# A factor sum over 12,500 binary fields: the bits of W in front of the left rows, one load for both, and plain loads of 4 and 8 chunks

## The chip, the cores and the metric

One core of one Trainium2 chip runs the kernel. The metric is the device time of one execution in microseconds; the median of three runs stands for a kernel.

## What is computed

`x0` is a matrix of zeros and ones (1024 rows of the batch, 12,500 fields, int32), `W` has 16 factors for each field (12,500 x 16, float32).

```python
m = (x0 > 0).astype(W.dtype)          # 1024 x 12500
s = m @ W                             # 1024 x 16
q = m @ jnp.sum(W * W, axis=-1)       # 1024
y = 0.5 * (jnp.sum(s * s, axis=-1) - q)
```

## The kernel before

The host lays the transposed x out so that partition p holds 97 consecutive fields ("chunks") of 1024 int32 each, the batch along the free dimension. The 84 fields that are left over (12,500 - 97 x 128) stand ahead of the chunks as 768 columns, packed onto all partitions: the "left rows". The last 21 chunks are split into their first seven batch tiles (`x_trunk`) and the eighth (`x_last`). W is a second input tensor, laid out as 99 blocks of 16 floats on each partition: 1584 columns, 792 KB in all.

VectorE first turns W into three bf16 parts and minus half of the sum of squares into three more (11 small steps, lines 165 to 185; the last one lets TensorE start). Then it makes 0/1 masks in bf16 (line 188): one of the left rows, then one of each pair of chunks into a ring of two buffers. TensorE multiplies each batch tile's mask with the 51 columns of the parts (line 269), and adds up in PSUM over all chunks. VectorE closes with a few steps, and SP stores 4 KB.

All of x is read from HBM once, as int32. Three ways lead into SBUF:

- SP's queue: W (line 114), then the plain loads (line 118), which keep int32. `PLAIN_LOADS = [8, 4]`: the first brings the left rows and 8 chunks (4480 KB), the second 4 chunks (2048 KB). A plain load has its own semaphore, `plain_loaded[n]`.
- POOL's queue, converting to bf16 on the way (so that half as many bytes are written as read): POOL waits for `plain_loaded[0]` (line 133), then issues 14 chunks into each of the two `x_half` buffers; load 3 and 4 (line 139) wait until VectorE has masked the buffer's last contents.
- After the third such wait, POOL issues everything that is left at once: 8 chunks into `x_half` (line 129), five loads of `x_trunk` (line 147), four of `x_last` (line 153).

VectorE takes the data in the same order: prep, mask of the left rows, six pairs of the plain loads, 28 pairs of the four `x_half` loads, four of the block, then trunk and last. It can run two pairs ahead of TensorE (`mask_used`).

Of the kernel before, what the change touches and what calls it, by code (L numbers as in the profile page):

```python
# [7 lines left out]
ALU = mybir.AluOpType  # L8
AX_X = mybir.AxisListType.X
F32 = mybir.dt.float32  # L10
BF16 = mybir.dt.bfloat16
I32 = mybir.dt.int32

P = 128
BATCH = 1024
# [5 lines left out]

CHUNKS = 97
TAIL = 21
MAIN = CHUNKS - TAIL
LEFT_ROWS = (64, 32)
LEFT = sum(BATCH * rows // P for rows in LEFT_ROWS)
ALL_CHUNKS = CHUNKS + len(LEFT_ROWS)
TRUNK_TILES = TILES - 1  # L30
TRUNK = TRUNK_TILES * P
# [1 line left out]

PLAIN_LOADS = [8, 4]
PLAIN = sum(PLAIN_LOADS)
HALF = 14
TURNS = 2
# [2 lines left out]
PAIR = 2  # L42
# [8 lines left out]
LAST_LOADS = [10, 6, 3, 2]  # L51


def build(nc: bass.Bass, x: bass.AP, W: bass.AP, out: bass.AP):

    FACTORS = W.shape[2]
    COLS = FACTORS + 1
    assert MAIN == PLAIN + 2 * TURNS * HALF + sum(k for _, _, k in BLOCKS) and PAIRS % RING == 0
    assert TRUNK_PAIRS % RING == 0 and sum(TRUNK_LOADS) == sum(LAST_LOADS) == TRUNK_PAIRS * PAIR + 1 == TAIL

    with ExitStack() as ctx:  # L61
        def sb(name, shape, dt):
            return ctx.enter_context(nc.sbuf_tensor(name, shape, dt))

        def sem(name):
            return ctx.enter_context(nc.semaphore(name))

        x_plain = sb("x_plain", [P, LEFT + PLAIN * BATCH], I32)
        x_half = [sb(f"x_half{h}", [P, HALF * BATCH], BF16) for h in range(2)]
        masks = sb("masks", [P, RING, PAIR * BATCH], BF16)  # L70
        x_trunk = sb("x_trunk", [P, TAIL * TRUNK], BF16)
        x_last = sb("x_last", [P, TAIL * P], BF16)
        mask_last = sb("mask_last", [P, TAIL * P], BF16)
        mask_left = sb("mask_left", [P, LEFT], BF16)
        w = sb("w", [P, ALL_CHUNKS, FACTORS], F32)
        w_rest = sb("w_rest", [P, ALL_CHUNKS, FACTORS], F32)
        w_sq = sb("w_sq", [P, ALL_CHUNKS, FACTORS], F32)
        q = sb("q", [P, ALL_CHUNKS], F32)
        q_half = sb("q_half", [P, ALL_CHUNKS], F32)
        q_rest = sb("q_rest", [P, ALL_CHUNKS], F32)  # L80
        wq_parts = sb("wq_parts", [P, ALL_CHUNKS, PARTS, COLS], BF16)
        sums = sb("sums", [P, TILES, COLS], F32)
        halves = sb("halves", [P, FACTORS], F32)
        y = sb("y", [P, TILES], F32)

        acc = ctx.enter_context(nc.psum_tensor("acc", [P, TILES, 512], F32))

        w_loaded = sem("w_loaded")
        plain_loaded = [sem(f"plain_loaded{n}") for n in range(len(PLAIN_LOADS))]
        half_loaded = [sem(f"half_loaded{h}") for h in range(2)]  # L90
        block_loaded = [sem(f"block_loaded{n}") for n in range(len(BLOCKS))]
# [2 lines left out]
        prep_done = sem("prep_done")  # L94
        left_ready = sem("left_ready")
# [11 lines left out]
        def block_start(n):  # L107
            return PLAIN + 2 * TURNS * HALF + sum(k for _, _, k in BLOCKS[:n])
# [2 lines left out]

        @block.sync
        def _(sp):
            sp.dma_start(w[:, :, :], W).then_inc(w_loaded, 16)  # L114
            a, end = 0, LEFT
            for n, k in enumerate(PLAIN_LOADS):
                end += k * BATCH
                sp.dma_start(x_plain[:, a:end], x[:, a:end]).then_inc(plain_loaded[n], 16)
                a = end
            sp.wait_ge(close_done, CLOSE_STEPS)  # L120
            sp.dma_start(out, y[:, :]).then_inc(out_stored, 16)
            sp.wait_ge(out_stored, 16)

        @block.gpsimd
        def _(pool):
            def load_block(n):
                h, c, k = BLOCKS[n]
                at = LEFT + block_start(n) * BATCH
                pool.dma_start(x_half[h][:, c * BATCH:(c + k) * BATCH],  # L129
                             x[:, at:at + k * BATCH]).then_inc(block_loaded[n], 16)  # L130


            pool.wait_ge(plain_loaded[0], 16)
            for b in range(2 * TURNS):
                if b >= 2:

                    pool.wait_ge(mask_ready, PLAIN_PAIRS + (b - 1) * HALF_PAIRS)
                at = LEFT + (PLAIN + b * HALF) * BATCH
                pool.dma_start(x_half[b % 2][:, :], x[:, at:at + HALF * BATCH]).then_inc(half_loaded[b % 2], 16)  # L139


            pool.wait_ge(mask_ready, PLAIN_PAIRS + (2 * TURNS - 1) * HALF_PAIRS)
            load_block(0)
            c = 0
            for n, k in enumerate(TRUNK_LOADS):
                at = LEFT + MAIN * BATCH + c * TRUNK
                pool.dma_start(x_trunk[:, c * TRUNK:(c + k) * TRUNK],  # L147
                               x[:, at:at + k * TRUNK]).then_inc(trunk_loaded[n], 16)
                c += k
            c = 0  # L150
            for n, k in enumerate(LAST_LOADS):
                at = LEFT + MAIN * BATCH + TAIL * TRUNK + c * P
                pool.dma_start(x_last[:, c * P:(c + k) * P], x[:, at:at + k * P]).then_inc(last_loaded[n], 16)  # L153
                c += k

        @block.vector
        def _(dve):

            def w_part(t):
                return wq_parts[:, :, t, 0:FACTORS]  # L160

            def q_part(t):
                return wq_parts[:, :, t, FACTORS]

            dve.wait_ge(w_loaded, 16)
            nc.vector.tensor_copy(w_part(0), w[:, :, :]).then_inc(prep_done, 1)  # L166
            nc.vector.tensor_tensor(w_sq[:, :, :], w[:, :, :], w[:, :, :], ALU.mult).then_inc(prep_done, 1)  # L167
            dve.wait_ge(prep_done, 1)
            nc.vector.tensor_tensor(w_rest[:, :, :], w[:, :, :], w_part(0), ALU.subtract).then_inc(prep_done, 1)  # L169
            dve.wait_ge(prep_done, 3)  # L170
            nc.vector.tensor_copy(w_part(1), w_rest[:, :, :]).then_inc(prep_done, 1)  # L171
            dve.wait_ge(prep_done, 4)
# [14 lines left out]
            def make_mask(dst, src):  # L187
                return nc.vector.tensor_scalar(dst, src, 0.0, None, ALU.is_gt)  # L188
# [2 lines left out]
                src = x_half[h][:, c * BATCH:(c + PAIR) * BATCH]  # L191
                make_mask(masks[:, slot, :], src).then_inc(mask_ready, 1)

            dve.wait_ge(plain_loaded[0], 16)
            make_mask(mask_left[:, :], x_plain[:, 0:LEFT]).then_inc(left_ready, 1)

            k = 0
            for n, count in enumerate(PLAIN_LOADS):
                dve.wait_ge(plain_loaded[n], 16)
                for _ in range(count // PAIR):  # L200
                    a = LEFT + k * PAIR * BATCH
                    dve.wait_ge(mask_used, k + 1)
                    make_mask(masks[:, k % RING, :], x_plain[:, a:a + PAIR * BATCH]).then_inc(mask_ready, 1)
                    k += 1

            with dve.Fori(0, TURNS, 1) as turn:
                for h in range(2):
                    dve.wait_ge(half_loaded[h], (turn + 1) * 16)
                    for n in range(HALF_PAIRS):
                        k = h * HALF_PAIRS + n  # L210
# [4 lines left out]
            for b, (h, c, count) in enumerate(BLOCKS):  # L215
                dve.wait_ge(block_loaded[b], 16)
                for n in range(count // PAIR):
                    k = block_start(b) // PAIR + n
# [3 lines left out]
            c = 0  # L222
            for n, count in enumerate(TRUNK_LOADS):
                dve.wait_ge(trunk_loaded[n], 16)
                while count:
                    k = min(PAIR, count)
# [11 lines left out]
            def add_parts(j, k):  # L238
                return nc.vector.tensor_reduce(  # L239
                    sums[:, j:j + k, :],  # L240
                    acc[:, j:j + k, 0:PARTS * COLS].rearrange("p j (t f) -> p j f t", t=PARTS),
                    AX_X, ALU.add)
# [12 lines left out]
            for n in range(1, len(LAST_LOADS)):  # L255
# [6 lines left out]
            nc.vector.tensor_tensor_reduce(out=halves[:, :], in0=last, in1=last, scale=0.5,  # L262
                                           scalar=sums[:, TRUNK_TILES, FACTORS:COLS], op0=ALU.mult, op1=ALU.add,
                                           accum_out=y[:, TRUNK_TILES:TILES]).then_inc(close_done, 1)

        @block.tensor
        def _(pe):
            def product(j, mask, weights, start=False, stop=False):
                return nc.tensor.matmul(acc[:, j, 0:PARTS * COLS], mask, weights,  # L269
                                        start=start, stop=stop, skip_group_check=True)  # L270

            def weights_of(chunk):
                return wq_parts[:, bass.ds(chunk, 1), :, :].rearrange("p c t f -> p (c t f)")
# [4 lines left out]
            for n, rows in enumerate(LEFT_ROWS):  # L278
                share = BATCH * rows // P
                for j in range(TILES):  # L280
                    g, a = j * P // share, at + j * P % share
                    last = product(j, mask_left[g * rows:(g + 1) * rows, a:a + P],
                                   wq_parts[g * rows:(g + 1) * rows, CHUNKS + n, :, :].rearrange("p t f -> p (t f)"),
                                   start=n == 0)
# [13 lines left out]
            def trunk_products(slot, c, weights, stop=False):  # L298
                for j in range(TRUNK_TILES):
                    a = c * TRUNK + j * P  # L300
                    last = product(j, masks[:, slot, a:a + P], weights, stop=stop)
                return last
# [7 lines left out]
            pe.wait_ge(mask_ready, PAIRS + TRUNK_PAIRS + 1)  # L310
            trunk_products(TRUNK_PAIRS % RING, 0, weights_of(CHUNKS - 1), stop=True).then_inc(acc_done, 1)

# [46 lines left out]
```

## Time and profile before

| | us |
|---|---|
| median of 3 runs (lowest, highest) | 129.26 (129.11, 129.28) |
| the profiled execution | 129.02 |
| its span, first to last instruction | 127.1 |
| VectorE busy | 50.7 |
| TensorE busy | 38.2 |
| POOL busy | 7.8 |

The profile is of one execution on this core. The span is 1.92 us shorter than the time of the same execution. The granted clock of TensorE is 0.718 of full speed in the mean. The page says how long each engine computes, how busy the 16 DMA engines are, and which chain of work ended last. GB/s on the page are bytes written; a converting load writes half of what it reads.

### The profile page before, as it was taken

How to read it: one execution, taken by the hardware profiler on the slowest of the kernel's cores; microseconds unless marked ns; L12 is line 12 of the kernel's file. 1: busy time of each engine (PE TensorE's matmuls, PEld its weight loads, DVE VectorE, ACT ScalarE, POOL GpSimd, SP SyncE). 2: the span in 40 equal slices, each digit the busy share in tenths (PEclk: the TensorE clock that was granted, in tenths of full speed). 3: DMA queues.
4: the chain of work that ended last, by engine and by line, in shares of the span. 5: the costliest groups of instructions: out<-in, count | busy, mean ns of one | idle time of the engine just before them, and what ended most of it. 6: DMA issues, size and time to landing. Idle time of an engine off the chain costs nothing.

```text
span 127.1 us, 1939 instructions
## 1 busy us (share of the span) xinstructions
PE 38.2 (30%) x792; PEld 32.9 (26%) x792; DVE 50.7 (40%) x71; POOL 7.8 (6%) x18
## 2 busy tenths in 40 slices
PE   0000015740008600058100284000970810815552
PEld 0000014630008500057100273000850800705441
DVE  0399979910017500068000482001751601532572
POOL 0000040000000100000100006900000000000000
PEclk9999999999999965557755559555586555555555
DMA  4999799797979797979797979697899999999980
GB/s 110 507 395 496 341 438 334 171 262 171 280 153 280 153 280 153 280 153 280 153 280 153 280 153 289 144 280 148 191 248 204 217 217 191 217 213 205 209 150 1
DMA packets 2594, 29.81 MB, mean 235 GB/s; under 512 B 416, under 2 KB 928, under 8 KB 1440
## 3 DMA queue, kind: packets, MB, share of 16 engines
q0 software_dynamic: 2016, 22.28, 82.9%
q1 hardware_dynamic: 576, 7.50, 14.3%
q8 instruction: 1, 0.02, 0.0%
q14 instruction: 1, 0.01, 0.0%
HBM read 52.06 MB, written 0.00 MB: 410 GB/s over the span
## 4 chain that ended last, share of the span: by engine, by line
DMA 82%; DVE 6%; PE 6%; issue 2%; POOL 2%; SPq 0%; DVEq 0%
DMA x_half<-x_dram 39%; DMA x_trunk<-x_dram 32%; DMA x_plain<-x_dram 11%; PE acc L269 6%; DVE masks L188 5%; POOL x_trunk L147 1%; DVE sums L239 1%; POOL x_half L129 0%; DVE mask_last L188 0%; SPq L114 0%; DVE sums L249 0%; DVE halves L262 0%; DVEq L212 0%; DVEq L61 0%
## 5 line engine op out<-in xcount | busy, mean ns | idle before, releaser
L269 PE MATMUL acc<-wq_parts,masks 128*128 x755 | 36.1, 213 | 66.6 <-DVE masks L188 65.9
L269 PEld LDWEIGHTS acc<-wq_parts,masks 128*128 128x128 bf16 x755 | 31.4, 114 | 71.3 <-issue 70.9
L188 DVE TENSOR_SCALAR masks<-x_half 128x2048 bf16<-128x2048 bf16 x32 | 21.7, 693 | 53.4 <-DMA x_half<-x_dram 49.2
L188 DVE TENSOR_SCALAR masks<-x_trunk 128x1792 bf16<-128x1792 bf16 (+1 forms) x11 | 6.4, 604 | 13.8 <-DMA x_trunk<-x_dram 12.9
L188 DVE TENSOR_SCALAR masks<-x_plain 128x2048 bf16<-128x2048 int32 x6 | 7.0, 1224 | 0.6 <-PE acc L269 0.6
L269 PE MATMUL acc<-wq_parts,mask_left 64*128 64x51 bf16 (+1 forms) x16 | 0.6, 216 | 18.4 <-DVE mask_left L188 18.4
L139 POOL DMA_DIRECT2D x_half<-x_dram x4 | 2.4, 593 | 58.1 <-DVE masks L188 42.5
L269 PEld LDWEIGHTS acc<-wq_parts,mask_left 64*128 64x128 bf16 (+1 forms) x16 | 0.4, 109 | 18.5 <-DVE wq_parts L185 18.4
L166 DVE CAST wq_parts<-w 128x1584 bf16<-128x1584 f32 x1 | 1.8, 1803 | 5.2 <-DMA w<-W_dram 5.2
L147 POOL DMA_DIRECT2D x_trunk<-x_dram x5 | 2.7, 557 | 0.0
L153 POOL DMA_DIRECT2D x_last<-x_dram x4 | 2.2, 602 | 0.0
L269 PE MATMUL acc<-wq_parts,mask_last 128*128 128x51 bf16 x21 | 1.6, 223 | 1.4 <-DVE mask_last L188 1.3
L173 DVE TENSOR_TENSOR wq_parts<-w_rest,wq_parts 128x1584 bf16<-128x1584 f32 x1 | 1.8, 1809 | 0.0
L171 DVE CAST wq_parts<-w_rest 128x1584 bf16<-128x1584 f32 x1 | 1.8, 1805 | 0.0
L169 DVE TENSOR_TENSOR w_rest<-w,wq_parts 128x1584 f32<-128x1584 f32 x1 | 1.8, 1803 | 0.0
L167 DVE TENSOR_TENSOR w_sq<-w 128x1584 f32<-128x1584 f32 x1 | 1.8, 1798 | 0.0
L175 DVE TENSOR_REDUCE q<-w_sq 128x99 f32<-128x1584 f32 x1 | 1.8, 1796 | 0.0
L269 PEld LDWEIGHTS acc<-wq_parts,mask_last 128*128 128x128 bf16 x21 | 1.1, 117 | 1.9 <-DVE mask_last L188 1.6
L129 POOL DMA_DIRECT2D x_half<-x_dram x1 | 0.5, 527 | 16.5 <-DVE masks L188 16.5
L188 DVE TENSOR_SCALAR mask_last<-x_last 128x1280 bf16<-128x1280 bf16 (+3 forms) x4 | 1.3, 333 | 0.3
L239 DVE TENSOR_REDUCE sums<-acc 128x119 f32<-128x357 f32 (+1 forms) x2 | 0.7, 370 | 0.9 <-PE acc L269 0.9
L188 DVE TENSOR_SCALAR mask_left<-x_plain 128x768 bf16<-128x768 int32 x1 | 0.7, 718 | 0.0
(13 smaller groups left out, 3.2 us busy)
## 6 DMA issues: line engine op xcount, KB each, us to landing
x_half<-x_dram POOLq DMA_DIRECT2D x4, 3584.0 KB, 27.8
x_plain<-x_dram SPq DMA_DIRECT2D x1, 4480.0 KB, 14.6
x_plain<-x_dram SPq DMA_DIRECT2D x1, 2048.0 KB, 21.0
x_half<-x_dram POOLq DMA_DIRECT2D x1, 2048.0 KB, 20.5
x_trunk<-x_dram POOLq DMA_DIRECT2D x1, 1792.0 KB, 29.5
x_trunk<-x_dram POOLq DMA_DIRECT2D x1, 1344.0 KB, 34.8
x_trunk<-x_dram POOLq DMA_DIRECT2D x1, 896.0 KB, 38.6
w<-W_dram SPq DMA_DIRECT2D x1, 792.0 KB, 4.4
```

The costliest lines, as they stand in the source:

```text
L139: pool.dma_start(x_half[b % 2][:, :], x[:, at:at + HALF * BATCH]).then_inc(half_loaded[b % 2], 16)
L147: pool.dma_start(x_trunk[:, c * TRUNK:(c + k) * TRUNK], x[:, at:at + k * TRUNK]).then_inc(trunk_loaded[n], 16)
L153: pool.dma_start(x_last[:, c * P:(c + k) * P], x[:, at:at + k * P]).then_inc(last_loaded[n], 16)
L166: nc.vector.tensor_copy(w_part(0), w[:, :, :]).then_inc(prep_done, 1)
L167: nc.vector.tensor_tensor(w_sq[:, :, :], w[:, :, :], w[:, :, :], ALU.mult).then_inc(prep_done, 1)
L169: nc.vector.tensor_tensor(w_rest[:, :, :], w[:, :, :], w_part(0), ALU.subtract).then_inc(prep_done, 1)
L171: nc.vector.tensor_copy(w_part(1), w_rest[:, :, :]).then_inc(prep_done, 1)
L173: nc.vector.tensor_tensor(w_part(2), w_rest[:, :, :], w_part(1), ALU.subtract).then_inc(prep_done, 1)
L175: nc.vector.tensor_reduce(q[:, :], w_sq[:, :, :], AX_X, ALU.add).then_inc(prep_done, 1)
L188: return nc.vector.tensor_scalar(dst, src, 0.0, None, ALU.is_gt)
L239: return nc.vector.tensor_reduce(sums[:, j:j + k, :], acc[:, j:j + k, 0:PARTS * COLS].rearrange("p j (t f) -> p j f t", t=PARTS), AX_X, AL ...
L269: return nc.tensor.matmul(acc[:, j, 0:PARTS * COLS], mask, weights, start=start, stop=stop, skip_group_check=True)
```

## The change

W is no input tensor of its own any more. The host views its bits as int32 and puts them in front of the left rows in x, with 80 unused columns ahead of them, so that the left rows begin at column 1664, a multiple of 128 (512 bytes). `x_plain` grows by these columns. The first plain load begins at column 80 (`W_AT`) and brings W, the left rows and the first 4 chunks: 6448 columns, 3224 KB. The second brings 8 chunks: 8192 columns, 4096 KB. The buffer and the semaphore of W are gone; the prep steps read W's bits in `x_plain` as float32, and wait for `plain_loaded[0]`. All other loads have the sizes of before and move 1664 columns further in x.

```diff
-PLAIN_LOADS = [8, 4]
+PLAIN_LOADS = [4, 8]
...
+    LEFT_AT = -(-ALL_CHUNKS * FACTORS // ALIGN) * ALIGN
+    W_AT = LEFT_AT - ALL_CHUNKS * FACTORS
+    X_AT = LEFT_AT + LEFT
...
-        x_plain = sb("x_plain", [P, LEFT + PLAIN * BATCH], I32)
+        x_plain = sb("x_plain", [P, X_AT + PLAIN * BATCH], I32)
...
-        w = sb("w", [P, ALL_CHUNKS, FACTORS], F32)
...
-            sp.dma_start(w[:, :, :], W).then_inc(w_loaded, 16)
-            a, end = 0, LEFT
+            a, end = W_AT, X_AT
             for n, k in enumerate(PLAIN_LOADS):
                 end += k * BATCH
                 sp.dma_start(x_plain[:, a:end], x[:, a:end]).then_inc(plain_loaded[n], 16)
...
-            dve.wait_ge(w_loaded, 16)
-            nc.vector.tensor_copy(w_part(0), w[:, :, :]).then_inc(prep_done, 1)
-            nc.vector.tensor_tensor(w_sq[:, :, :], w[:, :, :], w[:, :, :], ALU.mult).then_inc(prep_done, 1)
+            w = x_plain[:, W_AT:LEFT_AT].bitcast(F32).rearrange("p (c f) -> p c f", f=FACTORS)
+            dve.wait_ge(plain_loaded[0], 16)
+            nc.vector.tensor_copy(w_part(0), w).then_inc(prep_done, 1)
+            nc.vector.tensor_tensor(w_sq[:, :, :], w, w, ALU.mult).then_inc(prep_done, 1)
...
-            dve.wait_ge(plain_loaded[0], 16)
-            make_mask(mask_left[:, :], x_plain[:, 0:LEFT]).then_inc(left_ready, 1)
+            make_mask(mask_left[:, :], x_plain[:, LEFT_AT:X_AT]).then_inc(left_ready, 1)
...
-    x = np.ascontiguousarray(np.concatenate(laid + tail, axis=1))
-    w = np.ascontiguousarray(np.concatenate(w_laid, axis=1))
+    w_bits = np.ascontiguousarray(np.concatenate(w_laid, axis=1)).reshape(P, ALL_CHUNKS * factors).view(np.int32)
+    unused = np.zeros((P, -w_bits.shape[1] % ALIGN), np.int32)
+    x = np.ascontiguousarray(np.concatenate([unused, w_bits] + laid + tail, axis=1))
```

SP's whole program, first before, then changed, with the semaphores that each instruction waits for:

```order
L112 UNCONDITIONAL_BRANCH [waits barrier_Pool_Activation_PE_DVE_SP_release]
L114 DMA w<-W_dram 128x1584
L118 DMA x_plain<-x_dram 128x8960
L118 DMA x_plain<-x_dram 128x4096
L121 DMA out_dram<-y 128x8 [waits close_done]
L61 UNCONDITIONAL_BRANCH [waits out_stored]
```

```order
L118 UNCONDITIONAL_BRANCH [waits barrier_Pool_Activation_PE_DVE_SP_release]
L123 DMA x_plain<-x_dram 128x6448
L123 DMA x_plain<-x_dram 128x8192
L126 DMA out_dram<-y 128x8 [waits close_done]
L69 UNCONDITIONAL_BRANCH [waits out_stored]
```

Three loads have become two, and the 1584 columns of W stand at the head of the first. On POOL the order is that of before: its first `x_half` load waits for `plain_loaded0` in both, which now is the end of another load.

VectorE from the first prep step to the second pair of the second plain load, first before, then changed; the rows of the six prep steps between, which are alike, are left out by showing each program's first steps and then its last step and masks:

```order
L166 CAST wq_parts<-w 128x99x16 [waits w_loaded]
L167 TENSOR_TENSOR w_sq<-w 128x1584
L169 TENSOR_TENSOR w_rest<-w,wq_parts 128x1584 [waits prep_done]
...
L185 TENSOR_TENSOR wq_parts<-q_rest,wq_parts 128x99 [waits prep_done]
L188 TENSOR_SCALAR mask_left<-x_plain 128x768 [waits plain_loaded0]
L188 TENSOR_SCALAR masks<-x_plain 128x2048 [waits mask_used,plain_loaded0]
L188 TENSOR_SCALAR masks<-x_plain 128x2048 [waits mask_used] x3
L188 TENSOR_SCALAR masks<-x_plain 128x2048 [waits mask_used,plain_loaded1]
L188 TENSOR_SCALAR masks<-x_plain 128x2048 [waits mask_used]
```

```order
L174 CAST wq_parts<-x_plain 128x99x16 [waits plain_loaded0]
L175 TENSOR_TENSOR w_sq<-x_plain 128x1584
L177 TENSOR_TENSOR w_rest<-x_plain,wq_parts 128x1584 [waits prep_done]
...
L193 TENSOR_TENSOR wq_parts<-q_rest,wq_parts 128x99 [waits prep_done]
L196 TENSOR_SCALAR mask_left<-x_plain 128x768
L196 TENSOR_SCALAR masks<-x_plain 128x2048 [waits mask_used,plain_loaded0]
L196 TENSOR_SCALAR masks<-x_plain 128x2048 [waits mask_used]
L196 TENSOR_SCALAR masks<-x_plain 128x2048 [waits mask_used,plain_loaded1]
L196 TENSOR_SCALAR masks<-x_plain 128x2048 [waits mask_used] x3
```

The wait for the first plain load has moved from the mask of the left rows to the first prep step, and the wait for the second from the fifth pair of chunks to the third.

## Rows read from the trace of the kernel before

**Rows 1.** The page: the last chain's shares, and what was read from HBM.

```profile
HBM read 52.06 MB, written 0.00 MB: 410 GB/s over the span
...
DMA 82%; DVE 6%; PE 6%; issue 2%; POOL 2%; SPq 0%; DVEq 0%
```

**Rows 2.** The last chain in order of time: start us, us, what.

```profile
0.74 0.38 SPq L114
1.12 0.05 issue
1.17 14.61 DMA x_plain<-x_dram
15.78 0.30 issue
16.08 21.36 DMA x_half<-x_dram
37.44 0.03 issue
...
43.52 27.77 DMA x_half<-x_dram
...
79.48 40.20 DMA x_trunk<-x_dram
119.68 0.03 issue
```

**Rows 3.** Timeline: start us, us in total, engine, line, operation, count, idle before.

```profile
1.17 0.90 SPq L118 DMA_DIRECT2D x_plain<-x_dram  x2
5.16 1.80 DVE L166 CAST wq_parts<-w 128x1584 bf16<-128x1584 f32 x1 [5.16 <-DMA w<-W_dram]
18.93 7.01 DVE L188 TENSOR_SCALAR masks<-x_plain 128x2048 bf16<-128x2048 int32 x6 [0.63 <-PE acc L269]
37.56 1.29 DVE L188 TENSOR_SCALAR masks<-x_half 128x2048 bf16<-128x2048 bf16 x2 [11.63 <-DMA x_half<-x_dram]
54.47 1.29 DVE L188 TENSOR_SCALAR masks<-x_half 128x2048 bf16<-128x2048 bf16 x2 [11.24 <-DMA x_half<-x_dram]
71.41 1.29 DVE L188 TENSOR_SCALAR masks<-x_half 128x2048 bf16<-128x2048 bf16 x2 [11.28 <-DMA x_half<-x_dram]
88.32 1.29 DVE L188 TENSOR_SCALAR masks<-x_half 128x2048 bf16<-128x2048 bf16 x2 [11.21 <-DMA x_half<-x_dram]
```

**Rows 4.** The page's DMA issues: queue, count, KB written, us from issue to landing.

```profile
x_half<-x_dram POOLq DMA_DIRECT2D x4, 3584.0 KB, 27.8
x_plain<-x_dram SPq DMA_DIRECT2D x1, 4480.0 KB, 14.6
x_plain<-x_dram SPq DMA_DIRECT2D x1, 2048.0 KB, 21.0
...
w<-W_dram SPq DMA_DIRECT2D x1, 792.0 KB, 4.4
```

**Rows 5.** Windows: stretch, us, engines busy (x), PEclk, DMA share, GB/s written.

```profile
1.00:2.00 1.00, 0.00 (x0) 0.00 (x0) 0.00 (x0) 0.00 (x0) 1.00 0.59 89
2.00:3.00 1.00, 0.00 (x0) 0.00 (x0) 0.00 (x0) 0.00 (x0) 1.00 0.70 203
3.00:4.00 1.00, 0.00 (x0) 0.00 (x0) 0.00 (x0) 0.00 (x0) 1.00 1.01 418
...
15.50:19.50 4.00, 0.58 (x16) 0.41 (x16) 3.19 (x8) 1.31 (x2) 1.00 0.97 418
19.50:22.50 3.00, 1.74 (x32) 1.47 (x32) 3.00 (x4) 0.00 (x0) 1.00 1.49 333
22.50:37.40 14.90, 3.49 (x64) 2.95 (x64) 3.44 (x3) 0.00 (x0) 1.00 1.00 216
...
119.70:123.50 3.80, 1.84 (x35) 1.43 (x32) 2.59 (x7) 0.00 (x0) 0.50 1.04 182
```

**Rows 6.** The page's DMA queues: packets, MB, share of 16 engines.

```profile
q0 software_dynamic: 2016, 22.28, 82.9%
q1 hardware_dynamic: 576, 7.50, 14.3%
```

More of the change, by code:

```diff
@@ L17 @@
 PARTS = 3
+ALIGN = 128
 CHUNKS = 97
@@ L51, with build @@
 LAST_LOADS = [10, 6, 3, 2]
-def build(nc: bass.Bass, x: bass.AP, W: bass.AP, out: bass.AP):
-    FACTORS = W.shape[2]
+def build(nc: bass.Bass, x: bass.AP, out: bass.AP):
+    FACTORS = 16
     COLS = FACTORS + 1
+    LEFT_AT = -(-ALL_CHUNKS * FACTORS // ALIGN) * ALIGN
+    W_AT = LEFT_AT - ALL_CHUNKS * FACTORS
+    X_AT = LEFT_AT + LEFT
+    assert x.shape[1] == X_AT + CHUNKS * BATCH
     assert MAIN == PLAIN + 2 * TURNS * HALF + sum(k for _, _, k in BLOCKS) and PAIRS % RING == 0
@@ L86, in build @@
         acc = ctx.enter_context(nc.psum_tensor("acc", [P, TILES, 512], F32))
-        w_loaded = sem("w_loaded")
         plain_loaded = [sem(f"plain_loaded{n}") for n in range(len(PLAIN_LOADS))]
@@ L127, in load_block @@
                 h, c, k = BLOCKS[n]
-                at = LEFT + block_start(n) * BATCH
+                at = X_AT + block_start(n) * BATCH
                 pool.dma_start(x_half[h][:, c * BATCH:(c + k) * BATCH],
@@ L137, in _ @@
                     pool.wait_ge(mask_ready, PLAIN_PAIRS + (b - 1) * HALF_PAIRS)
-                at = LEFT + (PLAIN + b * HALF) * BATCH
+                at = X_AT + (PLAIN + b * HALF) * BATCH
                 pool.dma_start(x_half[b % 2][:, :], x[:, at:at + HALF * BATCH]).then_inc(half_loaded[b % 2], 16)
@@ L145, in _ @@
             for n, k in enumerate(TRUNK_LOADS):
-                at = LEFT + MAIN * BATCH + c * TRUNK
+                at = X_AT + MAIN * BATCH + c * TRUNK
                 pool.dma_start(x_trunk[:, c * TRUNK:(c + k) * TRUNK],
@@ L151, in _ @@
             for n, k in enumerate(LAST_LOADS):
-                at = LEFT + MAIN * BATCH + TAIL * TRUNK + c * P
+                at = X_AT + MAIN * BATCH + TAIL * TRUNK + c * P
                 pool.dma_start(x_last[:, c * P:(c + k) * P], x[:, at:at + k * P]).then_inc(last_loaded[n], 16)
@@ L163, in q_part @@
                 return wq_parts[:, :, t, FACTORS]
-            dve.wait_ge(w_loaded, 16)
-            nc.vector.tensor_copy(w_part(0), w[:, :, :]).then_inc(prep_done, 1)
-            nc.vector.tensor_tensor(w_sq[:, :, :], w[:, :, :], w[:, :, :], ALU.mult).then_inc(prep_done, 1)
+            w = x_plain[:, W_AT:LEFT_AT].bitcast(F32).rearrange("p (c f) -> p c f", f=FACTORS)
+            dve.wait_ge(plain_loaded[0], 16)
+            nc.vector.tensor_copy(w_part(0), w).then_inc(prep_done, 1)
+            nc.vector.tensor_tensor(w_sq[:, :, :], w, w, ALU.mult).then_inc(prep_done, 1)
             dve.wait_ge(prep_done, 1)
-            nc.vector.tensor_tensor(w_rest[:, :, :], w[:, :, :], w_part(0), ALU.subtract).then_inc(prep_done, 1)
+            nc.vector.tensor_tensor(w_rest[:, :, :], w, w_part(0), ALU.subtract).then_inc(prep_done, 1)
             dve.wait_ge(prep_done, 3)
@@ L200, in _ @@
                 for _ in range(count // PAIR):
-                    a = LEFT + k * PAIR * BATCH
+                    a = X_AT + k * PAIR * BATCH
                     dve.wait_ge(mask_used, k + 1)
@@ L347 @@
     assert at == fields
-    x = np.ascontiguousarray(np.concatenate(laid + tail, axis=1))
-    w = np.ascontiguousarray(np.concatenate(w_laid, axis=1))
+    w_bits = np.ascontiguousarray(np.concatenate(w_laid, axis=1)).reshape(P, ALL_CHUNKS * factors).view(np.int32)
+    unused = np.zeros((P, -w_bits.shape[1] % ALIGN), np.int32)
+    x = np.ascontiguousarray(np.concatenate([unused, w_bits] + laid + tail, axis=1))
     nc = bacc.Bacc("TRN2", target_bir_lowering=False, num_devices=1)
     x_dram = nc.dram_tensor("x_dram", x.shape, I32, kind="ExternalInput").ap()
-    W_dram = nc.dram_tensor("W_dram", w.shape, F32, kind="ExternalInput").ap()
     out_dram = nc.dram_tensor("out_dram", (P, TILES), F32, kind="ExternalOutput").ap()
-    build(nc, x_dram, W_dram, out_dram)
-    r = run_bass_kernel_spmd(nc, [{"x_dram": x, "W_dram": w}], core_ids=[0])
+    build(nc, x_dram, out_dram)
+    r = run_bass_kernel_spmd(nc, [{"x_dram": x}], core_ids=[0])
     return np.ascontiguousarray(r.results[0]["out_dram"].T).reshape(BATCH)
```

## The prediction

> **What bounds the kernel now.** I read the shares of the last chain first [rows 1]: 82% of the span is DMA, 6% VectorE, 6% TensorE. Then the same chain in order of time [rows 2]: SP's issues, the first plain load until 15.78 us, the first `x_half` load until 37.44, the third (issued at 43.52, as soon as its buffer was masked), then the trunk until 119.68. Each time VectorE was the one that waited, 11.2 to 11.6 us ahead of each `x_half` buffer [rows 3]. The reader should see one stream of bytes that hardly ever stops. Its steady rate: an `x_half` load reads 14 chunks of 524,288 bytes, 7.340 MB, and four of them were ready at 37.56, 54.47, 71.41 and 88.32 [rows 3], 16.92 us apart. That is 433.8 GB/s read. All of x and W is 52.06 MB [rows 1], so 120.0 us of the 127.1 are nothing but this rate.
>
> Is there a hole in the stream that a change of loads could close? Three checks. W is 0.811 MB, 1.87 us at that rate, and it was there at 5.16 [rows 3], so the stream behaves as if it had begun at 3.29. W and the first plain load are 5.399 MB, 12.45 us, and landed at 15.78 [rows 2]: 3.33. So the border between W's load and the next cost 0.04 us. From 15.78 to 37.44 the second plain load and the first `x_half` load landed, 9.437 MB, 21.75 us at the steady rate, in 21.66: no hole either, and that stretch holds the passage from SP's queue to POOL's. What can be gained lies ahead of 3.3 us, and behind 119.7, where the change does nothing.
>
> **The change, part by part.**
>
> *One issue and one border less.* SP's issue of W takes 0.38 us [rows 2], and the plain ones 0.90 for two, 0.45 each [rows 3]. The first load to go is now of the plain kind: 0.07 later at most. The border of 0.04 goes. Sum: +0.07 - 0.04, between -0.04 and +0.07; I take 0.
>
> *The start of the stream.* Between 2 and 3 us only 203 GB/s were written and between 1 and 2 us 89, though the engines were counted busy for 0.70 and 0.59 [rows 5]: rows of W moved slower there than later. A packet is one partition's row: SP's queue had 576, which is 4 loads and stores of 128 rows and 16 completions each [rows 6]. W's rows are 6.3 KB, those of the new first load 25.8 KB. If small rows are what is slow there, the second between 2 and 3 us could run at the full rate: (433.8 - 203) / 433.8 = 0.53 us gained. If it is the wait for the first bytes, which any load has, nothing. The nearest row is the border between W's small rows and the large ones, 0.04 us, so I take -0.1, with the ends 0 and -0.53.
>
> *The bytes.* The same 52.06 MB; the 80 unused columns are not loaded. The plain chunks are 12 in both, so just as many bytes are converted. 0. Each row of x in DRAM begins 6,656 bytes further apart; no row says that this matters, since the stream's rate is the same for all of its loads.
>
> *VectorE's start.* The first load, 3.301 MB, takes 7.61 us and lands at 3.33 + 7.61 = 10.9. The prep steps, which began at 5.16, begin there: 5.7 us later. From the first prep step to the first pair of masks it was 18.93 - 5.16 = 13.8 us [rows 3], with nothing in it that depends on a later load, so the first pair begins at 24.7 instead of 18.9. A pair takes 7.01 / 6 = 1.17 us. Two pairs are done at 27.0. Behind the prep wait all masks and TensorE; POOL doesn't.
>
> *POOL's start.* Its wait now ends at 10.9 and not at 15.78, and its two issues follow 0.30 later, at 11.2. Before, from 15.5 to 19.5 us the bytes written were still 418 GB/s, as of plain rows, and fell to 333 and 216 later [rows 5]: `x_half` came in 3.4 us after its issue. So it would enter at about 15 now, with (15 - 10.9) x 0.4338 = 1.8 MB of the second plain load's 4.194 done and 2.4 to come. That is the price of the earlier start: both queues share the engines.
>
> *When the second plain load lands.* Alone: 10.9 + 9.7 = 20.6. Before, it was issued at about 1.6 and landed 21.0 us later [rows 4], at 22.6; alone it would have been 15.78 + 2.097 MB at the rate = 20.6. The 2.0 us that it was late are one row of `x_half` (57,344 bytes read, at 433.8 / 16 = 27.1 GB/s per engine: 2.1 us). So the engines let one `x_half` row in ahead of what was left. Alternating row by row, the plain rows (32,768 bytes) get 36% of the stream: 2.4 MB at 0.158 MB per us is 15.4 us, so it lands at 30.4. Ends 20.6 and 30.4; I take 30.4, since the row of before shows the alternation. VectorE then waits from 27.0 to 30.4, and makes four pairs until 35.1.
> By the Trainium skill (DMA: Bandwidth & Descriptors, "Queues, rings and completion order") each DMA engine goes round the queues that have work, a packet at a time; the trace agrees, with the 2.0 us above. Served strictly in order of issue the load would land at 20.6, and the end would be the same by either.
>
> *What hides it.* The first `x_half` load is complete when both are: 37.4, as before. VectorE has 37.4 - 35.1 = 2.3 us to spare there. And even that is not the end of the cover. The third `x_half` load was issued at 43.52 and its predecessor in the queue landed at 54.47 [rows 2, 3]. Taking off the 3.4 us for a load to come in and about 1 us of landing, it would have to be issued by 50: 6.5 us more. From there on the kernel is the one of before, and so is the tail of 7.4 us.
>
> **Sum.** Against the profiled execution, 129.02: 0 (issue and border) - 0.1 (start) + 0 (all else) = 128.9. That execution lies 0.24 below the median of the three runs, so for the median: 129.26 - 0.1 = 129.2.
>
> **Rivals.**
>
> *The start gains more.* At the full 0.53 of the second microsecond: 128.7. For it speaks the low rate of that window at a high busy share; against it, that the rate of a stream's first microsecond is low for any load.
>
> *A load costs a fixed part in the stream.* W took 4.4 us from issue to landing [rows 4] and only 1.87 of them are bytes: 2.5 us fixed. Were it paid once for each load, one load less would give 129.26 - 2.5 = 126.7. Against it: the first plain load would then have landed at 5.16 + 2.5 + 10.6 = 18.3, and landed at 15.78. The Trainium skill (DMA: Bandwidth & Descriptors, "Anatomy of one DMA — SWDGE (gpsimd) path") fits a load as about 2.0 us and its bytes at 436 GB/s. Paid in series, that rule would give a gain of 2.0 us by estimate; the trace shows this part overlapped.
>
> *TensorE's clock at the end.* The granted clock was 0.50 (1.2 GHz) behind 119.7 [rows 5], where 1.84 us of its work lie. TensorE's bursts at the start move and stand closer to those of the first buffer; if the end fell into a stretch at 2.4 GHz, up to half of that, 0.9 us, would go: 128.3. It can't cost anything there, as it is at the lower level now.
>
> *Slower: the two queues side by side are less than one.* Before, they overlapped for about 3 us, and the stretch that holds it was right to 0.1 us, which is 3% of 3 us. Now they overlap for 15. At 3% less that is +0.45: 129.7. For it speaks only that it is unmeasured at this length. It decides as soon as the loss passes 1.7% of the overlap.
>
> *Slower: the second plain load starves.* If POOL's queue got the engines ahead of SP's, so that this load landed only behind both `x_half` loads, at about 54.4, VectorE could mask the first buffer only after its four plain pairs and would issue the third load at 54.4 + 4.7 + 6 = 65, 15 us after the 50 at which the stream runs dry: 144. It begins to cost at a landing of 39.3 or later (the 6.5 us of cover behind 37.5, less 4.7 us of masks). The landing at 22.6 speaks against it.
>
> **Chances.** No change that can be told: 0.62. Start gains 0.27 or more: 0.12. A fixed cost per load: 0.03. Clock: 0.06. Side-by-side loss: 0.12. Starvation: 0.02, other small losses 0.03. 0.2% (0.26 us) is about what a measurement of this kernel can tell from no change. So faster 0.21, same 0.62, slower 0.17. The range takes in the 0.53 us of the start below (128.7), and above most of the side-by-side case (129.6).
>
> **What would show it.** Right: VectorE's first step at 10.9, POOL's first issue at 11.2, the second plain load landing near 30 and VectorE idle for some 3 us after two pairs, the first `x_half` pair still at 37.5, the others 16.9 apart, the last trunk load at 119.6 to 119.7. The first `x_half` pair earlier than 37.4 by 0.2 or more would mean the start gained; later by as much, that the overlap costs. Later `x_half` issues moving while landings stay would show the cover. A third `x_half` landing more than 17 us behind the second would prove me wrong altogether.

## The result: 0.47 us faster, and the profile after

| | before | after |
|---|---|---|
| median of 7 runs (lowest, highest), us | 129.28 (128.94, 129.36) | 128.81 (128.68, 129.00) |
| profiled execution, us | 129.02 | 128.73 |
| its span, us | 127.1 | 126.8 |

The ratio is 0.997, 95% interval 0.9956 to 0.9983: a gain of 0.17% to 0.44%, 0.36% by the two medians. It is clear of zero and most likely above the 0.2% that I had named as the border. The forecast was 129.2 with no change that can be told. That the time still lies in the forecast's range is luck: the lower part of the range was there for a faster start of the stream, and the start gained nothing.

The start of the stream in the page's DMA issues and queues of the kernel after, beside [rows 4, 6]:

```profile
q0 software_dynamic: 2016, 22.28, 83.1%
q1 hardware_dynamic: 432, 7.50, 14.3%
...
x_plain<-x_dram SPq DMA_DIRECT2D x1, 4096.0 KB, 30.0
x_plain<-x_dram SPq DMA_DIRECT2D x1, 3224.0 KB, 10.2
```

SP's queue has 144 packets less, as one load of 128 rows and 16 completions is gone. The first load landed 10.2 us behind its issue at 0.74.

The last chain of the kernel after in order of time, beside [rows 2]:

```profile
0.74 10.19 DMA x_plain<-x_dram
10.93 0.30 issue
11.23 26.27 DMA x_half<-x_dram
37.49 0.03 issue
...
43.87 27.46 DMA x_half<-x_dram
...
79.78 39.57 DMA x_trunk<-x_dram
119.36 0.02 issue
```

And VectorE's timeline where it waits for a load, beside [rows 3]:

```profile
24.72 2.36 DVE L196 TENSOR_SCALAR masks<-x_plain 128x2048 bf16<-128x2048 int32 x2 [0.63 <-PE acc L276]
31.18 4.65 DVE L196 TENSOR_SCALAR masks<-x_plain 128x2048 bf16<-128x2048 int32 x4 [4.10 <-DMA x_plain<-x_dram]
37.62 1.29 DVE L196 TENSOR_SCALAR masks<-x_half 128x2048 bf16<-128x2048 bf16 x2 [1.78 <-DMA x_half<-x_dram]
...
88.38 1.30 DVE L196 TENSOR_SCALAR masks<-x_half 128x2048 bf16<-128x2048 bf16 x2 [10.98 <-DMA x_half<-x_dram]
...
106.46 1.16 DVE L196 TENSOR_SCALAR masks<-x_trunk 128x1792 bf16<-128x1792 bf16 x2 [5.34 <-DMA x_trunk<-x_dram]
...
119.38 0.63 DVE L196 TENSOR_SCALAR masks<-x_trunk 128x1792 bf16<-128x1792 bf16 x1 [0.99 <-DMA x_trunk<-x_dram]
```

Up to the fourth `x_half` load nothing is gained: the first buffer is there at 37.49 instead of 37.44, the fourth is taken up at 88.38 instead of 88.32. Then, in the kernel before, the same rows of the trunk's first and fourth load were:

```profile
107.45 1.16 DVE L188 TENSOR_SCALAR masks<-x_trunk 128x1792 bf16<-128x1792 bf16 x2 [6.38 <-DMA x_trunk<-x_dram]
...
119.71 0.63 DVE L188 TENSOR_SCALAR masks<-x_trunk 128x1792 bf16<-128x1792 bf16 x1 [1.00 <-DMA x_trunk<-x_dram]
```

So in these two executions the whole gain arises between 98 and 107 us, a place that no line of the change touches: 0.99 us at the first trunk load, 0.33 at the fourth and 0.30 at the end. What lies there is in the DMA view. The kernel before, from 105.9 to 106.45 us (queue, packets, MB, share of the 16 engines):

```profile
q0 software_dynamic: 15, 0.11, 95.7%
q14 instruction: 1, 0.01, 3.7%
```

One packet of instructions, 3.7% of 16 engines over 0.55 us, is 0.33 us of a single engine. The kernel after has the same packet, between 106.45 and 107. Each load ends with sixteen completions, one of each engine, and VectorE goes on at the last of them. If the engine that fetches instructions has time to spare, the fetch is hidden; if it is among the last, every later landing waits for it. That was the first theory, A. The expectations below compare it with others, each with a letter of its own.

### The profile page after: what moved, and what is told of

Its sections match the earlier page's. It is cut to its first block, busy times and chain, and to the rows that moved or that the text cites. A ratio compares the mean times of both kernels' runs of the same rounds, so it can differ in the third digit from the quotient of the medians.

```text
span 126.8 us, 1938 instructions
## 1 busy us (share of the span) xinstructions
PE 39.9 (31%) x792; PEld 34.8 (27%) x792; DVE 50.7 (40%) x71; POOL 7.8 (6%) x18
## 4 chain that ended last, share of the span: by engine, by line
DMA 82%; PE 6%; DVE 6%; issue 2%; POOL 2%; DVEq 0%
DMA x_half<-x_dram 42%; DMA x_trunk<-x_dram 31%; DMA x_plain<-x_dram 8%; PE acc L276 6%; DVE masks L196 5%; POOL x_trunk L152 1%; DVE sums L246 1%; POOL x_half L134 0%; DVE mask_last L196 0%; DVE sums L256 0%; DVE halves L269 0%; DVEq L219 0%; DVEq L69 0%
## 5 line engine op out<-in xcount | busy, mean ns | idle before, releaser
L276 PE MATMUL acc<-wq_parts,masks 128*128 x755 | 37.7, 219 | 58.9 <-DVE masks L196 58.3
L276 PEld LDWEIGHTS acc<-wq_parts,masks 128*128 128x128 bf16 x755 | 33.3, 118 | 63.3 <-issue 62.8
L174 DVE CAST wq_parts<-x_plain 128x1584 bf16<-128x1584 f32 x1 | 1.8, 1803 | 11.0 <-DMA x_plain<-x_dram 11.0
L177 DVE TENSOR_TENSOR w_rest<-x_plain,wq_parts 128x1584 f32<-128x1584 f32 x1 | 1.8, 1803 | 0.0
L175 DVE TENSOR_TENSOR w_sq<-x_plain 128x1584 f32<-128x1584 f32 x1 | 1.8, 1798 | 0.0
## 6 DMA issues: line engine op xcount, KB each, us to landing
x_plain<-x_dram SPq DMA_DIRECT2D x1, 3224.0 KB, 10.2
```

The source lines that it names most:

```text
L174: nc.vector.tensor_copy(w_part(0), w).then_inc(prep_done, 1)
L175: nc.vector.tensor_tensor(w_sq[:, :, :], w, w, ALU.mult).then_inc(prep_done, 1)
L177: nc.vector.tensor_tensor(w_rest[:, :, :], w, w_part(0), ALU.subtract).then_inc(prep_done, 1)
```

## The experiments

All times are medians, with the lowest and highest. Where a run left work out, its expectation says which.

**First group** (the kernel before on the same chip: 129.12).

The sizes alone:

```diff
-PLAIN_LOADS = [8, 4]
+PLAIN_LOADS = [4, 8]
```

> The kernel before with plain loads of 4 and 8 chunks, W still a load of its own. Theory A (the gain comes from which DMA engine is the last one: in the trace before, an 8 KB instruction fetch between 105.9 and 106.45 us falls on an engine that was already among the last, and the landings of the trunk loads are 0.3 to 1.0 us later from there on; in the trace after it falls on an engine that has time to spare): the landings up to the block (97.9) are those of before within 0.1, and the end lies either at 129.3 or at 128.8, according to how the sixteen engines start; W's small first rows are kept, so I expect 129.2 (before level). Theory B (sizes 4 and 8, so the earlier start of POOL's loads, bring the gain): 128.8.

Measured: 129.23 (128.99 to 129.38), ratio 0.9998 (0.9976 to 1.002). The sizes, and with them POOL's start 4.6 us earlier, bring nothing: theory B falls.

The merge alone, in the changed kernel:

```diff
-PLAIN_LOADS = [4, 8]
+PLAIN_LOADS = [8, 4]
```

> The changed kernel with plain loads of 8 and 4 chunks: W still comes in the first load. Theory A: the first rows are large as in the changed kernel, so the spread between the engines is that of the changed kernel and the time is 128.8. Theory B (the sizes bring it): 129.3. First VectorE step at about 15.7.

Measured: 128.76 (128.59 to 128.92), ratio 0.997 (0.9953 to 0.9988). The whole gain is with W's move into the first load.

The fetch, first attempt, in both kernels:

```diff
-            for n, rows in enumerate(LEFT_ROWS):
+            for n, rows in enumerate(LEFT_ROWS[:1]):
...
-                last.then_inc(mask_used, 1)
+                last.then_inc(mask_used, 2)
...
-                    for c in range(PAIR):
+                    for c in range(1):
                         weights = weights_of(turn * (RING * PAIR) + (s * PAIR + c))
...
-                    for c in range(PAIR):
+                    for c in range(1):
                         last = trunk_products(s, c, weights_of(turn * (RING * PAIR) + (MAIN + s * PAIR + c)))
```

> The kernel before with TensorE's program shortened: it leaves out the products of every second chunk of both loops and of the second group of left rows, all loads and masks stay. Theory A with the fetch being TensorE's own instructions: the fetch comes later than the last trunk load, so the trunk's landings come earlier than before: first trunk mask at 106.5 and not 107.45, the last one at 119.2 and not 119.71; time some 0.5 below before, and a few tenths more for the shorter products at the end (some 128.3). If the fetch is not TensorE's: the landings of before (119.7). Theory C (the gain of the change comes from the start of the stream): 119.7 as well.

> The changed kernel with the same products left out. Theory A: without the fetch in front of the trunk landings both kernels have the same last trunk mask within 0.1 us (119.2), and the same time within 0.15 us. Theory C: it stays 0.4 us faster than before_half.

Measured: before_half 129.33 (129.04 to 130.12), after_half 128.63 (128.50 to 128.86). The fetch did not go: it lies between 105 and 106 us in the one and between 104 and 105 in the other. So it isn't TensorE's, and half of TensorE's work is worth nothing to the kernel before and at most 0.2 us to the one after. The row that matters is another one. VectorE at the fourth `x_half` load of before_half, and then of after_half:

```profile
89.38 4.92 DVE L188 TENSOR_SCALAR masks<-x_half 128x2048 bf16<-128x2048 bf16 x7 [12.07 <-DMA x_half<-x_dram]
```

```profile
88.36 4.92 DVE L196 TENSOR_SCALAR masks<-x_half 128x2048 bf16<-128x2048 bf16 x7 [12.01 <-DMA x_half<-x_dram]
```

With W apart the stream was 1.0 us behind here, long before any fetch. It is one execution, of 129.57 us, and so among the longer ones of that kernel. But theory A does not hold alone.

**Second group** (before: 129.28). VectorE's program shortened, in both kernels:

```diff
-            nc.vector.tensor_copy(w_part(0), w[:, :, :]).then_inc(prep_done, 1)
-            nc.vector.tensor_tensor(w_sq[:, :, :], w[:, :, :], w[:, :, :], ALU.mult).then_inc(prep_done, 1)
+            nc.vector.memset(wq_parts[:, :, :, :], 0.0).then_inc(prep_done, 1)
             dve.wait_ge(prep_done, 1)
...
+            nc.vector.tensor_copy(w_part(0), w[:, :, :]).then_inc(prep_done, PREP_STEPS - 1)
```

> The kernel before with nine of VectorE's prep instructions left out: the parts are a memset and one cast of W, so that its program is nine instructions shorter ahead of the trunk. If the 8 KB instruction fetch at 105 to 106.5 is VectorE's, it moves behind the last trunk landing or goes, and the last trunk mask moves from 119.71 to 119.2 (all landings keep the spread of the sixteen engines): some 128.8. If the fetch stays at 106, VectorE isn't its owner and the time is that of before, 129.2.

> The changed kernel with the same nine instructions left out. If the fetch goes: last trunk mask at 119.2 instead of 119.38, 0.1 to 0.2 us gained on the changed kernel, and no more than 0.15 us from before_noprep. If it stays: 128.8, and 0.4 us below before_noprep.

Measured: before_noprep 129.13 (128.98 to 130.05), after_noprep 128.62 (128.52 to 128.80). The fetch moved when VectorE's program got nine instructions shorter, so it is VectorE's: in before_noprep it lies in the last stretch of the trunk, 119 to 120 us:

```profile
q14 instruction: 1, 0.01, 2.0%
```

The stretch from the fourth `x_half` load to the fourth trunk load is now the same in both, 30.87 us (88.71 to 119.58, and 88.41 to 119.28), 0.5 less than in the kernel before (31.39). That is the fetch's price where it falls on a late engine. But the distance of the two kernels stayed: 0.51 us in the medians. The part that was expected to vanish didn't. And before_noprep gained only 0.15 us on the kernel before, where 0.5 was expected. Two things ate the rest in its profiled execution: the fourth `x_half` load was taken up 0.39 us later (88.71 against 88.32), and the fetch, now behind the fourth trunk load, put back the fifth. That one's mask begins 1.33 us behind the fourth's, and did so after 1.11 before:

```profile
120.82 0.39 DVE L188 TENSOR_SCALAR masks<-x_trunk 128x896 bf16<-128x896 bf16 x1 [0.49 <-DMA x_trunk<-x_dram]
```

```profile
120.91 0.39 DVE L171 TENSOR_SCALAR masks<-x_trunk 128x896 bf16<-128x896 bf16 x1 [0.70 <-DMA x_trunk<-x_dram]
```

W's place in the queue:

```diff
-            sp.dma_start(w[:, :, :], W).then_inc(w_loaded, 16)
             a, end = 0, LEFT
             for n, k in enumerate(PLAIN_LOADS):
                 end += k * BATCH
                 sp.dma_start(x_plain[:, a:end], x[:, a:end]).then_inc(plain_loaded[n], 16)
+                if n == 0:
+                    sp.dma_start(w[:, :, :], W).then_inc(w_loaded, 16)
```

> The kernel before, with W's load issued second, behind the first plain load (all three loads, the same bytes). So far the merge alone gives the gain (loads of 8 and 4 with W merged: 128.76; loads of 4 and 8 with W apart: 129.23). Theory S (small rows at the head of the stream leave the sixteen DMA engines uneven, and the one that later takes an instruction fetch is then among the last): with large rows first, 128.8 even with three loads. Theory N (a third load in SP's queue costs by itself): 129.2. VectorE's plain pairs end near 38.4 now, inside the cover.

Measured: 129.21 (128.95 to 129.33), ratio 0.9987 (0.9971 to 1.0002). With the large rows first it is still at the level of before: theory S falls.

One more small load at the head of SP's queue, in the changed kernel:

```diff
+            sp.dma_start(x_plain[:, 0:W_AT], x[:, 0:W_AT]).then_inc(tiny_loaded, 16)
             a, end = W_AT, X_AT
...
+            sp.wait_ge(tiny_loaded, 16)
             sp.wait_ge(close_done, CLOSE_STEPS)
```

> The changed kernel with one more load at the head of SP's queue: the 80 unused columns, 320 bytes a row, 40 KB in all, that nobody reads. It adds 0.1 us of bytes and an issue of 0.4. Theory S: back to the level of before, 129.2 or more. Theory N: also 129.2. If neither: 128.9 to 129.0 (bytes and issue alone). With the run of W second it tells small rows first from one more load.

Measured: 129.31 (129.15 to 129.54). It tells less than I had hoped. The issue of 0.43 and 0.1 us of bytes ahead of the first real load make 0.5 of its 0.50 us over the changed kernel, so the time speaks neither for nor against an effect of the extra load as such. Its trace says a little more, see below the table.

**Third group** (before: 129.24). When the loads are issued, how many there are, and of what. First the kernel before:

```diff
+                if n == 1:
+                    sp.wait_ge(w_loaded, 16)
                 sp.dma_start(x_plain[:, a:end], x[:, a:end]).then_inc(plain_loaded[n], 16)
```

> The kernel before, with SP's third load (the 4 plain chunks) issued only once W has landed (5.1 us), not at 1.6. So far three loads issued one behind the other at the start give 129.2 to 129.3, with small rows first or second, and two give 128.8; without the instruction fetch the distance is the same (129.13, 128.62). Theory T (it is the third issue, running until 2.1 us while the sixteen engines move their first rows, that puts one engine behind): first x_half pair at 37.5, 128.8 to 128.9. Theory Q (a third load in SP's queue costs wherever it is issued): 129.2. Theory W (a load of W by itself costs): 129.2.

Measured: 129.21 (128.93 to 129.74), ratio 0.9993 (0.9977 to 1.0009). That speaks against theory T; Q and W expected it.

The other three edit the changed kernel.

```diff
-PLAIN_LOADS = [4, 8]
+PLAIN_LOADS = [4, 4, 4]
```

> The changed kernel with three plain loads of 4 chunks, all issued at the start. Theories T and Q: 129.2, first x_half pair at 37.7 or later. Theory W (only the small load of W matters): 128.8.

Measured: 128.56 (128.50 to 128.81), ratio 0.9949 (0.993 to 0.9967). Three loads at the head of SP's queue, and no loss: theories T and Q fall together.

```diff
-PLAIN_LOADS = [4, 8]
+PLAIN_LOADS = [4, 4, 4]
...
+                if n == 2:
+                    sp.wait_ge(plain_loaded[0], 16)
```

> The same three loads of 4 chunks, the third issued only once the first has landed (10.9 us). Theory T: 128.8. Theory Q: 129.2.

Measured: 128.73 (128.52 to 128.76).

```diff
+            nc.gpsimd.memset(scratch[:, :], 0.0).then_inc(started, 1)
             pool.wait_ge(plain_loaded[0], 16)
...
+                if n == 1:
+                    sp.wait_ge(started, 1)
```

> The changed kernel with its second load issued only when a memset of a buffer of its own on POOL is done, some 2 to 4 us in, so that a single load is issued while the engines start. Theory T: the last engine is earlier still, 128.6 to 128.8, and a candidate that beats both kernels. Theory Q: 128.8, as the number of loads is that of the changed kernel. A gap behind the first load can't open, as that one takes until 10.

Measured: 128.76 (128.47 to 128.85), that is the changed kernel. When the second load is issued doesn't matter either. The candidate that beats both kernels, which theory T held possible, did not show.

merge444 also tried the cover that the prediction had worked out, harder than the change does. Its third plain load lands only at 39.57 us, behind the first `x_half` load (VectorE and POOL, in order of time):

```profile
39.59 2.36 DVE L196 TENSOR_SCALAR masks<-x_plain 128x2048 bf16<-128x2048 int32 x2 [10.27 <-DMA x_plain<-x_dram]
...
47.98 0.53 POOL L144 DMA_DIRECT2D x_half<-x_dram  x1 [35.66 <-DVE masks L196]
54.47 1.30 DVE L196 TENSOR_SCALAR masks<-x_half 128x2048 bf16<-128x2048 bf16 x2 [6.78 <-DMA x_half<-x_dram]
...
71.39 1.29 DVE L196 TENSOR_SCALAR masks<-x_half 128x2048 bf16<-128x2048 bf16 x2 [11.14 <-DMA x_half<-x_dram]
```

The third `x_half` load is issued at 47.98, 4.5 us later than before, and still within the limit of 50 that the prediction had named; the next landings are where they always were.

### All profiles side by side

One execution each. The columns are the start of VectorE's first mask of the fourth `x_half` load and of the fourth trunk load, as in the rows above, and the stretch between them.

| kernel | median | fourth `x_half` | fourth trunk | between |
|---|---|---|---|---|
| W apart: before | 129.28 | 88.32 | 119.71 | 31.39 |
| sep48 | 129.23 | 88.61 | 119.99 | 31.38 |
| w_second | 129.21 | 88.53 | 119.90 | 31.37 |
| before_late | 129.21 | 88.70 | 120.08 | 31.38 |
| before_half | 129.33 | 89.38 | 120.37 | 30.99 |
| before_noprep | 129.13 | 88.71 | 119.58 | 30.87 |
| W in the first load: after | 128.81 | 88.38 | 119.38 | 31.00 |
| merge84 | 128.76 | 88.45 | 119.33 | 30.88 |
| after_half | 128.63 | 88.36 | 119.28 | 30.92 |
| merge444 | 128.56 | 88.29 | 119.19 | 30.90 |
| merge444_late | 128.73 | 88.29 | 119.44 | 31.15 |
| after_late | 128.76 | 88.50 | 119.54 | 31.04 |
| after_noprep | 128.62 | 88.41 | 119.28 | 30.87 |
| small load ahead: tiny_first | 129.31 | 89.11 | 119.97 | 30.86 |

Two terms stand in it (without the last line). With W apart the fourth `x_half` load is taken up at 88.71 in the mean of six, with W in the first load at 88.38 in the mean of seven, and there with far less scatter (88.29 to 88.50, against 88.32 to 89.38). And of the five kernels with W apart whose fetch lies ahead of the trunk's landings, four pay the full 0.5 us for it (31.37 to 31.39 against 30.87), while the six with W in the first load pay 0.01 to 0.28. The two means differ by 0.33 us in the first term and, with the fetch in place, by 0.32 in the second (31.30 and 30.98), together more than the 0.47 of the medians; single executions can't split it better than that. The execution profiled before is a lucky one in the first term and pays in full in the second, which is why its trace alone pointed only at the fetch.

The traces hold both terms engine by engine. These are the sixteen completions of a load, in us from the span's start; the last one is the landing:

| load | kernel | first | last but one | last |
|---|---|---|---|---|
| fourth `x_half` | before | 87.75 | 88.21 | 88.21 |
| | after | 87.81 | 88.22 | 88.27 |
| first trunk | before | 105.92 | 106.41 | 107.42 |
| | after | 106.00 | 106.39 | 106.44 |
| fourth trunk | before | 118.72 | 119.17 | 119.68 |
| | after | 118.79 | 119.23 | 119.36 |

Behind the fetch a single engine of the kernel before stands alone, 1.01 us and then 0.51 behind the next one, while its other fifteen are where those of the kernel after are. That is the second term. The first is the distance between the engines too: with W apart the first engine has its part of the fourth `x_half` load at 87.84 and the last at 88.60 (means of the six), with W in the first load at 87.77 and 88.27 (means of the seven). Most of the 0.33 us is at the slow end. tiny_first has 88.16 and 88.99: its first engine is 0.39 later, close to the 0.43 of the extra issue, but its engines lie 0.83 apart, more than in any of the seven (0.33 to 0.61).

## Why the prediction was right or wrong, point by point

- **The stream is the bound, and its start is unchanged.** Right. The first load of 3.301 MB landed at 10.93, so the stream behaves as begun at 10.93 - 7.61 = 3.32, against 3.33 before. The -0.1 that I took for the start is not in the profiles, nor is the rival's 0.53. The rate of 203 GB/s between 2 and 3 us, on which that rival rested, was misread. A window counts a row whole where its transfer begins. In the kernel after, 310 and then 103 GB/s are 0.413 MB, the first row of 25.8 KB on each of the sixteen engines, and from 3 to 4 us comes the second:

```profile
1.00:2.00 1.00, 0.00 (x0) 0.00 (x0) 0.00 (x0) 0.00 (x0) 1.00 1.26 310
2.00:3.00 1.00, 0.00 (x0) 0.00 (x0) 0.00 (x0) 0.00 (x0) 1.00 0.32 103
3.00:4.00 1.00, 0.00 (x0) 0.00 (x0) 0.00 (x0) 0.00 (x0) 1.00 0.96 413
```

The first row kept an engine busy for 1.26 + 0.32 = 1.58 us, the second for 0.96: 0.6 us lost. Before [rows 5], 89 and 203 GB/s are 46 rows of W, 2.9 for each engine, in 0.59 + 0.70 = 1.29 us. At the 0.24 us of a row between 3 and 4 us (66 rows in 1.01) they would have taken 0.70: again 0.6 lost. So the loss at the start is the same for small and large rows, and there was nothing to gain.

- **VectorE's and POOL's start.** Right: 10.95 (forecast 10.9), POOL's issue at 11.23 (11.2), the first pair at 24.72 (24.7).
- **The second plain load.** Forecast 30.4 by alternating rows, 20.6 in order of issue: it landed at 31.16, 30.0 us behind its issue, and VectorE stood still for 4.10 us where I had 3.4. The 0.8 us are in part my rounding: `x_half` enters at 11.2 + 3.4 = 14.6 and not at 15, and with 14.6 the same sum gives 31.0. That it comes so close is in part luck, as thirteen of the sixteen engines had their rows by 28.8 and three were one `x_half` row later, from 30.9 on. Here the trace agrees with the round of the queues that the prediction cites from the Trainium skill (DMA: Bandwidth & Descriptors, "Queues, rings and completion order").
- **What hides it.** Right: 1.78 us of VectorE's slack were left ahead of the first buffer (forecast 2.3), which came at 37.49 (37.4). The third `x_half` load was issued at 43.87 instead of 43.52, and landed as before. The limit of 50 us for the third issue stood at 47.98 in merge444; what lies beyond it was not tried.
- **"From there on the kernel is the one of before."** This is the step that failed, together with the term "0 (all else)" of the sum: behind that zero lies the whole gain, 0.47 us in the medians and 0.33 at the fourth trunk load of the two profiles. The -0.1 that the sum did hold was for the start and did not come. The last trunk landing that I had read, the fourth load's, was forecast at 119.6 to 119.7 and came at 119.36. I had taken the sixteen DMA engines for one stream with one rate. The first engine of the fourth trunk load was done at 118.72 before and 118.79 after, so there nothing was gained; but a load is done with its slowest engine, and how far that one lies behind the mean differs between the two kernels, as does whether the instruction fetch hits it. The border check in the prediction (0.04 us between W and the next load) measured the last engine at two landings of one execution, and that execution was a lucky one: the fourth buffer of its siblings with W apart came 0.2 to 1.1 us later.
- **The rivals.** Start: falls, as above. Side-by-side loss: the overlap is some 16 us long now and the first buffer is 0.05 us later in the profiled execution; it falls. Starvation: falls, with the landing at 31.16. A fixed cost per load: one load less gained 0.47 and not 2.5 us, and it falls altogether with merge444, which has as many loads as the kernel before and is the fastest. TensorE's clock: the granted clock behind 119.7 was 0.50 as before. In after_half it was 1.00 there, and the last 21 products still took the 1.63 us of before; that rival's 0.9 us was far too large, as these products did not get shorter. Why they didn't, no run separates.

What stays open is why a load of W by itself leaves the engines less even. They are so from the first landing on: its sixteen completions lie 0.63 to 1.20 us apart in the six kernels with W apart, and 0.47 to 0.63 in the seven with W in the first load. Its place in the queue (w_second), the moment of the issues (before_late) and the number of loads (merge444) are ruled out. Two things are left that always changed together: W as a DRAM tensor of its own with rows of 6.3 KB, and the layout of x, whose rows begin 6,656 bytes further apart and whose first load starts at another column in all kernels with W merged. A kernel with W apart and x laid out as in the changed one would separate them; it wasn't run. tiny_first is the only one with the new layout and small rows, and its engines lie as far apart as those of kernels with W apart. That leans to the small load as the cause, but it is one execution, and its median is blurred by its late start.

Open too is which engine the fetch falls on. In the kernel after it falls on one that had most of the 0.5 us to spare, as only 0.13 of it is seen (31.00 against 30.87); the trace names no engine, so whether that is the merge's doing or chance of the build isn't shown.

merge444 has the lowest median, 128.56, but the changed kernel wasn't run beside it, and the ranges (128.50 to 128.81, 128.68 to 129.00) overlap. It beats the kernel before (interval of the ratio 0.993 to 0.9967); whether it beats the changed one is open.

## What to carry to other kernels

When DMA bounds a kernel, the rate of all engines together is only the floor of the sum: each load ends with the slowest of the sixteen, so an uneven start and a single instruction fetch on the wrong engine last until the end. Here they were worth some 0.3 us each. Compare landings of the same load over several executions, and its first completion with its last, before calling a stream free of holes; a single profile can show the one term and hide the other. And when a change of two parts moves the time, run each part alone first: here one line (the sizes) was worth nothing and the other all of it.

## What the runs showed that I had not expected

- A fetch of VectorE's instructions is one packet of 0.33 us on one DMA engine, and it put all later landings back by 0.5 us in four of five kernels with W apart; nine instructions less in VectorE's program moved it by 13 us, from 106 to 119.
- Half of TensorE's products left out, at the full granted clock, brought no more than 0.2 us (128.63 against 128.81) in one kernel and nothing in the other.
- VectorE may stand still for 10.27 us in the middle of the plain masks (merge444) at no cost: POOL's third load was issued 4.5 us later, and landed no later.
